# The order of TensorE's work in an attention slot: transposed pair and next scores ahead of the small products and the value block

## The diff under test

The body of a slot on PE is cut into `scores(k)`, `turned_scores(k)` and the rest. Up to slot 14 the scores of slot k stay at the head of slot k. From slot 14 on slot k is: transposed pair of k, scores of k + 1, small products, value block. The waits of each part are the same as before; no other engine's program changes.

```diff
-            def body(k):
+            def scores(k):
+
                 if k < S_SLOTS:
                     ...
+            def turned_scores(k):
+
+                if LAG_T <= k < T_END:
+                    n = k - LAG_T
+                    t, i = divmod(n, 8)
+                    kt, jj = divmod(i, 2)
+                    if k == LAG_T:
+                        pe.wait_ge(s_r0, 10)
+                    if i == 0:
+                        pe.wait_ge(s_mx_in, 32 * (t + 1))
+                    pe.wait_ge(s_s_max, min(k, S_SLOTS))
+                    if k >= S_SLOTS:
+                        pe.wait_ge(s_e_done, n - 1)
+                    for half in range(2):
+                        mm = pe.matmul(bank[2 * scoreT_pair(k) + half], columns(stK[t % 4], half, jj, KROWS)[:, P * kt:P * kt + P],
+                                       columns(stQ[t % 4], half, jj, KROWS), start=True, stop=True)
+                    mm.then_inc(s_st_mm, 1)
+
+            def body(k):
+                if k <= LAG_T:
+                    scores(k)
+                turned_scores(k)
+                if k >= LAG_T:
+                    scores(k + 1)
                 t = at_slot(k, 8)
                 ...
                 for r, b in enumerate(REL_SLOT):
                     if b <= k < b + 4:
                         relative(r, k - b)
-                if LAG_T <= k < T_END:
-                    ...
-                    mm.then_inc(s_st_mm, 1)
```

## The computation

```
qm, km, vm = per-head q, k, v            # sequences of 512, head width 8
att = softmax(einsum('nqd,nkd->nqk', qm, km))
att_out = einsum('nqk,nkd->nqd', att + rel_bias_by_distance, vm) @ Wo.T + bo
...
x = x + layernorm(attention block); x = x + layernorm(shared expert + top-2 experts)
```

## The kernel as it stood

| what | value |
| --- | --- |
| median of 3 runs | 415.62 us (415.02 to 417.61) |
| the profiled execution, its own time | 412.7 us |
| its span in the trace | 410.4 us |
| PE busy | 327.9 us (80%) |
| DVE busy | 310.8 us (76%) |
| ACT busy | 251.2 us (61%) |
| POOL busy | 206.3 us (50%) |
| DVE reductions of scores (L892), 128 | 154.6 us, 1217 ns each, 30.5 us idle ahead of them |
| ACT exponentials (L1220), 128 in two groups | 86.3 and 42.3 us, 1019 and 1020 ns each |
| PE value products (L1487) | 46.1 and 22.1 us busy |
| chain that ended last | PE 43%, DVE 27%, issue 11%, POOL 5% |

### Profiler output for the unedited kernel

The page is one execution under the profiler, slowest core; times in us unless marked ns, Lnnn a source line. Parts: engine busy times, 40 slices in busy tenths (PEclk is TensorE's granted clock), DMA queues, the critical chain, the costliest instruction groups (busy, mean ns, idle before and its releaser), DMA issues.

```text
span 410.4 us, 7772 instructions
## 1 busy us (share of the span) xinstructions
PE 327.9 (80%) x2043; PEld 148.9 (36%) x2043; DVE 310.8 (76%) x753; ACT 251.2 (61%) x522; POOL 206.3 (50%) x337
## 2 busy tenths in 40 slices
PE   5498669888888888888888898866788999999240
PEld 1232111112222222222222232355567777776240
DVE  3779783678988999999999983344797878887391
ACT  2445332767787777877788779941455555556441
POOL 6174000011366457676675757875850555555163
PEclk9979787999999999999999999955999999999585
DMA  7579894438584573745747272564212223221522
GB/s 178 106 203 178 227 283 97 99 68 242 114 205 87 88 188 74 202 102 79 196 98 184 57 200 60 163 187 123 60 39 58 75 79 90 81 73 40 171 83 73
DMA packets 119897, 51.38 MB, mean 125 GB/s; under 512 B 81936, under 2 KB 112912, under 8 KB 119856
## 3 DMA queue, kind: packets, MB, share of 16 engines
q1 hardware_dynamic: 116048, 45.88, 46.7%
q0 software_dynamic: 2272, 4.67, 3.4%
q10 hardware_dynamic: 1536, 0.34, 0.5%
HBM read 23.97 MB, written 26.76 MB: 124 GB/s over the span
## 4 chain that ended last, share of the span: by engine, by line
PE 43%; DVE 27%; issue 11%; POOL 5%; DMA 5%; ACT 4%; SPq 2%; POOLq 0%; ACTq 0%; DVEq 0%
DVE nmx L892 15%; PE pv_ps L1487 9%; PE pair L1550 6%; PE pair L1436 4%; PE pair L1392 4%; PE pair L1538 3%; DVE arena L914 3%; PE pair L1529 3%; PE pair L1531 3%; PE pair L1530 3%; PE m_ps L1319 2%; DMA arena<-biasF 1%; POOL xsD L616 1%; DMA stK<-stack 1%; DVE run L884 1%
## 5 line engine op out<-in xcount | busy, mean ns | idle before, releaser
L892 DVE TENSOR_REDUCE nmx<-pair 128x2 f32<-128x1024 f32 x128 | 154.6, 1217 | 30.5 <-PE pair L1392 30.0
L1220 ACT ACTIVATE arena<-pair 128x1024 f32<-128x1024 f32 x86 | 86.3, 1019 | 33.0 <-PE pair L1436 31.8
L1436 PE MATMUL pair<-stQ,stK 50*128 50x512 bf16 x256 | 50.9, 395 | 17.1 <-DVE nmx L892 14.9
L1392 PE MATMUL pair<-stK,stQ 48*128 48x512 bf16 x256 | 52.1, 403 | 10.1 <-DMA stK<-stack 6.9
L704 POOL DMA_INDIRECT accD<-yb,goal x39 | 37.4, 958 | 39.8 <-DVE goal L989 37.9
L1220 ACT ACTIVATE E_late<-pair 128x1024 f32<-128x1024 f32 x42 | 42.3, 1020 | 11.8 <-PE pair L1436 11.3
L1487 PE MATMUL pv_ps<-arena,vap 128*16 128x512 f32 x344 | 46.1, 608 | 0.0
L935 DVE TENSOR_TENSOR hb<-sl,pair 128x256 f32<-128x256 f32 x55 | 23.1, 420 | 25.2 <-ACT sl L1230 23.2
L1230 ACT ACTIVATE sl<-pair 128x256 f32<-128x256 f32 x55 | 21.1, 383 | 32.7 <-PE pair L1531 32.7
L1392 PEld LDWEIGHTS pair<-stK,stQ 48*128 48x128 bf16 x256 | 12.6, 94 | 75.1 <-DVE nmx L892 32.3
L616 POOL DMA_INDIRECT xsD<-arena,dest x32 | 35.2, 1099 | 6.1 <-issue 6.1
(11 more groups left out here) (230 smaller groups left out, 665.7 us busy)
## 6 DMA issues: line engine op xcount, KB each, us to landing
xsD<-zero SPq DMA_DIRECT2D x8, 1032.0 KB, 7.5
arena<-biasF SPq DMA_DIRECT2D x16, 262.0 KB, 5.5
attD<-arena SPq DMA_DIRECT2D x16, 256.0 KB, 2.1
arena<-in_wexp SPq DMA_DIRECT2D x9, 384.0 KB, 4.1
stQ<-stack SPq DMA_DIRECT2D x32, 96.0 KB, 3.2
stK<-stack SPq DMA_DIRECT2D x32, 96.0 KB, 3.4
xg<-xsD SPq DMA_DIRECT2D x39, 64.5 KB
stack<-parts SPq DMA_DIRECT2D x6, 384.0 KB, 3.3
```

The costliest lines, as they stand in the source:

```text
L892: ve.tensor_reduce(nmx[:, t % 2, jj, :, qt], pair[score_pair(k)][:], AX.X, ALU.max, negate=True).then_inc(s_s_max, 1)
L1220: ac.activation(E[n % 6], pair[scoreT_pair(k)][:], ACT.Exp).then_inc(s_e_done, 1)
L1392: mm = pe.matmul(bank[2 * score_pair(k) + half], columns(stQ[t % 4], half, jj, STACK)[:, P * qt:P * qt + P], columns(stK[t % 4], half, jj, ...
L1436: mm = pe.matmul(bank[2 * scoreT_pair(k) + half], columns(stK[t % 4], half, jj, KROWS)[:, P * kt:P * kt + P], columns(stQ[t % 4], half, jj ...
```

## Expected

The prediction took VectorE to become the limit once the value block left its loop with TensorE. From 415.6 us it took 9.8 and 1 and added 4.5, giving 409.3; it predicted 409.5 us, range 404 to 415.5.

## Timing with the edit

The edit cost 2.8% of the run time.

| | before | changed |
| --- | --- | --- |
| median | 415.32 us (414.47 to 417.61, 4 runs) | 431.06 us (426.63 to 441.71, 4 runs) |
| ratio | | 1.0283, 95% interval 1.0205 to 1.0361 |
| span of the profiled execution | 410.4 us | 424.5 us |

The change made the kernel 2.8% slower by the ratio, some 11.7 us. Every ratio leaves out runs over 1.5% above the fastest of their own kernel, here two of the four of the changed kernel (441.71 and 433.88 us).

The account below looks back on a forecast made before the run.

Parts of the forecast that it names:

- VectorE's loop with TensorE: Light stretches from slot 14: a two-slot turn takes 3.04 us, VectorE idles 0.61; without the value block VectorE becomes the limit.
- 9.8 us of VectorE's idle time from 100 us on: VectorE's idle time before reductions, put down to scores, outside the 14.3 us before 100 us; all 9.8 us can go.
- the part before 100 us: 14.3 us of VectorE's idle time, mostly staying because relative products, 0.99 us a slot, fill TensorE; gain 1 us.
- two things hold the gain back: Scores queued for the previous slot's exponential, and ScalarE's later copy of the maxima; 4 to 5 us, 4.5 in the sum.
- the next scores' wait for an exponential: In TensorE's queue the next scores wait for the previous slot's exponential, ahead of small products and value block; no separate size.
- the late copy of the maxima: ScalarE's copy, once per tile, comes behind two more pairs; 0.3 to 0.4 us for each of about 13 tiles.
- a slower outcome: Extra ScalarE operations delay exponentials; about 1 us per tile lost against 0.7 gained, 419.5 us; slower by over 1%: 0.09.

## Afterwards

### Why the prediction was wrong

The prediction was 409.5 us, range 404 to 415.5, and 0.09 for slower by over 1%. The kernel went from 415.3 to 431.1 us by medians, and by the ratio it is 2.8% slower. The main cause is the place of one small product: the turning of a tile's maxima, once per 8 slots. With the turning alone put back ahead of the transposed pair, and the scores still ahead of the other small products and the value block, the kernel took 1.0053 of the time before instead of 1.0283: 9.5 of the 11.7 us lost.

- **That VectorE's loop with TensorE would open.** The prediction read that max reduction, transposed pair, value block and next scores follow each other in 3.04 us, with 0.61 us of idle VectorE, and that the value block would leave this loop. The order is what it said, but it gains little: with the turning back, the tiles at full clock that end at slots 72, 88, 104 and 120 took 12.92 to 13.03 us instead of 13.15 to 13.19, and those that end at slots 56 and 64 took 0.2 to 0.3 us more than before.
- **That 9.8 us of VectorE's idle time from 100 us on could go.** Between 100 and 245 us, where all of it lay, VectorE waits 8.4 us for scores in the changed kernel, and 10.1 with the turning back. Even in the best variant (turning back, clock held by filler products) 4.5 us stayed, and the kernel gained 1.1%, 4.5 us. The prediction took all the idle time as gain.
- **That the part before 100 us would give 1 us.** From slot 14, the first with another order, to slot 32 the changed kernel was 0.9 us faster (36.28 instead of 37.15 us). By slot 40, at 104 us, that and more was lost.
- **That two things hold the gain back, and that together they cost 4 to 5 us.** This is the step that failed. The first, the next scores' wait for an exponential ahead of small products and value block, was named and stood in the sum with nothing: it measured 19.7 us from 100 to 245 us, none before. The second, the late copy of the maxima, was priced at 0.3 to 0.4 us a tile. The delay itself was near that: ScalarE's wait for the turning grew from 8.2 us in 14 tiles to 15.3 in 15, 0.4 us each. But it was priced as a delay of one engine, and it is a chain over three: the turning is late, ScalarE's copy waits for it, the exponential behind the copy in ScalarE's program waits though its input is ready, the scores of the slot after wait for that exponential (1.53 us at the tile's end shown), and since these now stand ahead of them in TensorE's program, gate products and value block wait too. VectorE's subtraction waits for the same copy, and its next reduction stands behind it: 12.7 us from 60 to 280 us, 0.8 before. With ScalarE's exponential moved ahead of the copy and TensorE's order as changed, the scores' waits for exponentials fell from 19.7 to 7.7 us and the kernel to 1.0125. With the late turning alone, in the order of before, the loss was 5.4 us at full clock, more than the term gave; there the scores waited for no exponential, and 4.6 us of waits for VectorE's part in splitting the maxima lay at gate and rank products.
- **No term for TensorE's clock.** The sum had none. Before, the granted clock was 1.00 from 100 to 260 us; in the changed kernel it was 0.87 between 180 and 260, with value blocks of 1.91 us where 1.05 is usual. Four products per tile that nobody reads, put into TensorE's wait for the exponential at the tile's end, brought the changed kernel from 1.0283 to 1.0152, 5.4 us; three of them with the turning back brought 1.0053 to 0.9890, 6.7 us. With the turning back, what the moved scores gain they lose again when their waits for exponentials leave TensorE idle.
- **That a slower outcome would come from extra operations of ScalarE, 1 us per tile.** The mechanism named (a delayed exponential holds scores at the head, and they hold the value block) is one of those at work, but it was given to all of ScalarE's extra operations in all slots, and a chance of 0.09. With the turning back the other extra operations are where they were, the scores still wait 14.1 us for exponentials from 100 to 245 us, and 0.5% is lost, not 2.8%.

The Trainium skill bears on two of these. "TensorE: Matmul & The Clock Gate", in the table at its head, calls the queues of ScalarE and VectorE strict first in, first out. The trace agrees: a transposed pair begun at 159.49 us had its exponential at 161.51 us, behind the copy, which waited 0.90 us. The same page, section "A second HAM failure mode: psum-queue depth-cycling", tells of a kernel in which short idle spells between groups of matmuls made the clock go to and fro between its two levels. Here too: all twelve tile ends of the changed kernel between 90 and 250 us had a wait of 1.3 to 1.6 us for an exponential, and at five of them the clock fell to half.

What stays open: which waits bring a drop and which don't. Of two waits of 1.53 us in the changed kernel the one that ended at 162.65 us kept clock 1.00, and with the one that ended at 247.91 the clock fell (0.53 from 247 to 258 us). With the turning back, all four drops from 100 to 245 us came behind waits of 0.72 us, none behind the six of 0.98 to 1.17. The kernel before waited up to 0.9 us for VectorE, 13.7 us between 100 and 245 us, and kept its clock; with the late turning alone it was 16.4 us, and it kept it too. Open is also how the loss splits. The 5.4 us of waiting (late turning alone, clock held) and the 5.4 us of clock (unread products in the changed kernel) each came from a different kernel, and putting the turning back took away some of both. Nor is the turning all: with the next scores behind all small products and only the transposed pair ahead of the turning, ScalarE's wait for it was as short as before (5.6 us, 6.4 before, from 100 to 245 us), and the kernel still took 1.0168, with VectorE waiting 18.9 us for scores instead of 9.8.

### What to carry to other kernels

Before moving an instruction forward on one engine, list what it now passes: the consumer of a passed product waits longer, and so does everything behind it in its engine's program, even work whose input is ready (here an exponential that began 2.0 us after its input's matmul). Here a product of 0.38 us that starts a chain over two engines had to stay ahead of the work that may wait. A wait that you can name but have not priced still belongs in the sum, with a bound. And where a trace shows half clock behind waits of TensorE, as here, price a new wait by the clock as well as by its length.

### What the runs showed of the hardware

- Products without a reader made the kernel faster: 1.0053 to 0.9890 with three f32 128x128 products per tile. The granted clock from 140 to 220 us was 1.00 with them and 0.91 without.
- With the turning back, a wait of 0.72 us that ended at 154.98 us was followed by a granted clock of 0.50 from 157 to 163 us, and the tile took 15.17 us instead of about 13.
- Neither the total of TensorE's waiting nor the length of one wait tells here whether the clock drops: 16.4 us for VectorE between 100 and 245 us in many short waits kept clock 1.00; 19.7 us for exponentials, up to 1.6 us at a time, did not. And in one kernel the clock fell behind each of four waits of 0.72 us and behind none of six of 0.98 to 1.17 (turning back, 100 to 245 us).
